# Cross-attention and feed-forward kernel: moving the attention scores of a tile from the end of one gate stage to the start of the next, with a new order of start-up work

## The chip, the cores and the metric

The kernel runs on one core of a Trainium2 chip. The metric is the device time of one execution in microseconds (us); the median of three runs is given for the kernel before. One execution was also recorded by the hardware profiler, and every row below is from that record. Its engines are TensorE (PE; its weight loads are PEld), VectorE (DVE), ScalarE (ACT), GpSimd (POOL) and SyncE (SP), which issues all transfers.

## The reference

The input is 32 sequences of 128 tokens with width 256, a context of 32 x 128 x 512, and a 0/1 mask of the tokens. All numbers are float32.

```python
x = x + xattn(ctx, layernorm(x), mask, mask, W_src, b_src, W_tgt, b_tgt, W_out, b_out)
x = x + ffn(layernorm(x), w1, s1, w2, s2, h1, t1, h2, t2, w3, s3)

# xattn(src, tgt): 8 heads of 32
k, v = split((src @ W_src.T + b_src) * mask)
q = (tgt @ W_tgt.T + b_tgt) * mask
attn = softmax(where(mask == 0, -inf, q @ k.T / sqrt(32)))
out = concat(tgt, attn @ v) @ W_out.T + b_out

# ffn(x): hidden width 1024; each w holds only -1, 0 and 1, and s is a scale for each output column
h = silu((x @ w1.T) * s1) * ((x @ w2.T) * s2)
h = gelu((h @ h1.T) * t1)
h = gelu((h @ h2.T) * t2)
out = (h @ w3.T) * s3
```

## The kernel before, in words

A tile is two sequences (256 tokens), and there are 16 tiles. Each engine runs a program of its own, written out by hand, and they meet only at semaphores: there is no planner, and the order of the lines is the order of the work on that engine. All weights stay on the chip. The tokens of the feed-forward part are split into a high half and a low half (`hi`, `lo`), so that each product with an exact weight is two fast passes.

The loop over tiles is pipelined over four of them. While `f` is in the feed-forward part, tile `a = f + 1` is in attention, tile `n = f + 2` is projected to keys, queries and values, and tile `m = f + 3` is loaded and normalised. In one turn of the loop TensorE does two parts:

- `gates_part` (line 623): four quarters of the gate and up products (`gate_up`), then the transposes, `project_k`, `project_q`, `project_v` and the `scores` of tile `n`.
- `middle_part` (line 640): quarters 4 to 11 of the two hidden layers (`middle`), with `attend(a)` and `out_proj(a)` ahead of quarter 8 and `transpose_x2(a)` ahead of quarter 10, and then `ffn_out`.

The scores lie in PSUM (`S`, four banks). VectorE adds the mask and copies them to SBUF (`mask_scores`, line 911, one call for each sequence `j`), takes the row maximum (`row_max`, line 918), and ScalarE takes the exponentials (`exps`, line 742). VectorE then divides by the sums (`normalise`, line 926) and turns 32 x 32 blocks (`turn_blocks`, line 939); SP writes the result to DRAM and loads it back in another order (`turn_p`, line 290), first for `j = 0`, then for `j = 1`, and `attend` (line 496) waits for those loads. VectorE also turns the products in PSUM into `g` (`gate_times_up`, line 999), splits them into halves (`split`, line 1008), and adds bias and mask to the keys (`bias_mask_k`, line 877), whose bank `G[1]` `project_v` writes next: it waits for `kT_ready` (line 423). `gate_up` waits for the `g` of two quarters earlier (line 574), `project_v(1)` for the third quarter of tile 0 (line 425).

At the start the large weights arrive in 22 chunks of 512 KB, and `s3`, the scale of the last layer, after them (line 344). Each chunk is looked at (are the low 16 bits of every weight zero?) by ScalarE, VectorE or GpSimd, as `on_act`, `on_dve` and `on_pool` say, and GpSimd then casts it (`cast`, line 1205). When all looks are summed, a flag sends every engine's later work down the fast branch (`all_exact`) or the general one. GpSimd's casts wait for steps of tile 0 (`h_ready`, `probs_ready`), so that they are spread over it.

Of the kernel before, what the change touches and what calls it, by code (L numbers as in the profile page):

```python
# [15 lines left out]
KD, KC, KH = D // P, DC // P, HID // P  # L16
# [5 lines left out]
EARLY = 2 * KD  # L22
# [17 lines left out]
def program(nc, x, ctxT, mask_row, mask_col, wsT, wvT, wtT, woT, b_cols, b_v, b_out, w1T, w2T, h1T, h2T,  # L40
            w3T, s_cols, s3, out):
    st = ExitStack()
    with st:
# [188 lines left out]
        chunks = [(src[:, k:k + CH // W.shape[2], :], raw[:, k:k + CH // W.shape[2], :], W[:, k:k + CH // W.shape[2], :])  # L232
                  for src, raw, W in big for k in range(0, W.shape[1], CH // W.shape[2])]
        assert len(chunks) == CHUNKS
        on_act = [0, 1, 2, 3, 4, 5, 10, 11, 12, 13, 14, 15, 16, 17, 20, 21]
        on_dve = [6, 7, 18, 19]
        on_pool = [8, 9]

        def wait_x(engine, a):

# [27 lines left out]
        def _(sp):  # L268
# [87 lines left out]
            with sp.If(all_exact):  # L356
                sp.sem_inc(raw_loaded, 80)
            with sp.Else():
                sp.wait_ge(chunk_cast, EARLY + KH)
                sp.wait_ge(up_done, at("up_done", 0, 4))  # L360
                sp.wait_ge(raw_loaded, 32)
                for src, raw, _ in big[:3]:
                    sp.dma_start(raw[:], src).then_inc(raw_loaded, 16)
                sp.wait_ge(chunk_cast, CHUNKS)
                for src, raw, _ in big[3:]:
                    sp.dma_start(raw[:], src).then_inc(raw_loaded, 16)
            load_mask_col(2)
            tile(0, 1, 3)
# [10 lines left out]
        def _(pe):  # L379
# [200 lines left out]
            def middle(f, q, half, general):  # L580

                W, hi, lo = ((H1, H1_raw), hAh, hAl) if q < 8 else ((H2, H2_raw), hBh, hBl)
                if half == 0 and q in (4, 8) and isinstance(f, int) and f == 0:
                    pe.wait_ge(chunk_cast, EARLY + (q // 4) * KH)
                    if q == 8 and general:
                        pe.wait_ge(raw_loaded, 112)
                if half == 0 and q == 4:
                    pe.wait_ge(sil_ready, at("sil_ready", f, KH))
                elif half == 0 and q == 5:
                    pe.wait_ge(g_ready, at("g_ready", f, KH))  # L590
                elif half == 0:
                    pe.wait_ge(gelu_ready, at("gelu_ready", f, 2 * (q - 5)))
                m = 2 * (q % 4) + half

                def ready(k):
                    if m == 0 and k % 2 == 0:
                        pe.wait_ge(h_ready, at("h_ready", f, q - 4 + k // 2 + 1))

                ins = ffn_group(F[q % 2][:, half, :], W, slice(m * P, (m + 1) * P), hi, lo, general, ready)
                if half:  # L600
                    ins.then_inc(mid_done, 1)
# [21 lines left out]
            def gates_part(f, a, n, general):  # L623

                first = isinstance(f, int) and f == 0
                for q in range(4):
                    gate_up(f, q, general)
                    if first and q == 0:
                        scores(1)
                if first:  # L630
                    project_v(1)
                if n is not None:
                    transposes_x(n)
                    project_k(n, 0)
                    project_k(n, 1)
                    project_q(n)
                    project_v(n)
                    scores(n)

            def middle_part(f, a, general):  # L640

# [49 lines left out]
            with pe.If(early_exact):  # L691
                pe.wait_ge(chunk_cast, EARLY)
                first_gates(False)
                pe.wait_ge(flag_ready, 2)
                all_exact = pe.value_load(flag[0:1, 1:2], min_val=0, max_val=1)
                with pe.If(all_exact):
                    tiles(False)
                with pe.Else():
                    pe.wait_ge(raw_loaded, 80)
                    tiles(True)  # L700
            with pe.Else():
                pe.wait_ge(raw_loaded, 32)
                first_gates(True)
                pe.wait_ge(raw_loaded, 80)
                tiles(True)


# [1 line left out]
        def _(act):  # L709
# [83 lines left out]
            def tile(f, a, n):  # L793

                first = isinstance(f, int) and f == 0
                for q in range(4):
                    silu(f, q)
                    if first:
                        look((on_act[6:7], on_act[7:9], on_act[9:10], on_act[10:13])[q])
                if n is not None:  # L800
                    copy_xnT(n)
                if first:
                    look(on_act[13:16])
                if a is not None:
                    exps(a, 0)
                    exps(a, 1)
# [39 lines left out]
        def _(dve):  # L846
# [181 lines left out]

            def scale_out(f, j):
                dve.wait_ge(out_done, at("out_done", f, j + 1))  # L1030
                if j == 0 and isinstance(f, int) and f == 0:
                    dve.wait_ge(s3_loaded, 16)
                dve.wait_ge(stored[j], at("stored", f - 1, 16))
                V.tensor_tensor(y[:, j, :], F[j][:, 0, :], s3_bc[:], ALU.mult).then_inc(scaled[j], 1)

# [20 lines left out]
            def tile(f, a, n, m):  # L1056

                first = isinstance(f, int) and f == 0
                keep_residual(f)
                gate_times_up(f, 0)  # L1060
                if first:
                    mask_scores(1, 0)
# [3 lines left out]
                gate_times_up(f, 1)  # L1066
                split(f, 1)
                gate_times_up(f, 2)
                if first:
                    row_max(1, 0)  # L1070
                    ln1_apply(2)
                gate_times_up(f, 3)
                split(f, 2)
                split(f, 3)
                if first:
                    bias_v(1)
                if first:
                    mask_scores(1, 1)
                    row_max(1, 1)
                    for c in on_dve[2:]:  # L1080
                        look(c)
                if n is not None:
                    bias_mask_k(n)
                if first:
                    count_low_bits(1, CHUNKS)
                if n is not None:
# [11 lines left out]
                    turn_blocks(a, 1)  # L1098
                for q in range(4, 8):
                    split(f, q)  # L1100
                if n is not None:
                    mask_scores(n, 0)
                    row_max(n, 0)
                if a is not None:
                    residual_ln2_stats(a)
                    ln2_apply(a)
# [1 line left out]
                split(f, 9)  # L1108
                if a is not None:
                    x2_lo(a)  # L1110
                if n is not None:
                    mask_scores(n, 1)
                split(f, 10)
                if m is not None:
                    ln1_stats(m)
                    ln1_apply(m)
                split(f, 11)
                if n is not None:
                    row_max(n, 1)
                scale_out(f, 0)  # L1120
                scale_out(f, 1)
                add_residual(f, 0)
# [30 lines left out]
            mask_bias(1)  # L1153
            look(on_dve[1])
            dve.wait_ge(scales_loaded, 16)
            tile(0, 1, 2, 3)
            with dve.Fori(1, TILES - 3) as i:
                tile(i, i + 1, i + 2, i + 3)
# [6 lines left out]
        def _(pool):  # L1165
# [67 lines left out]
            inverse_std1(1)  # L1233
            inverse_std2_0(0)
            inverse_std2_0(1)
            pool.wait_ge(x2_ready, at("x2_ready", 0, 2))
            for n in on_pool:
                look(n)
            pool.wait_ge(h_ready, at("h_ready", 0, 1))
            cast(EARLY)  # L1240
            inverse_std1(2)
            cast(EARLY + 1)
            pool.wait_ge(h_ready, at("h_ready", 0, 2))
            for n in range(EARLY + 2, EARLY + 4):
                cast(n)
            pool.wait_ge(h_ready, at("h_ready", 0, 4))
            for n in range(EARLY + 4, EARLY + KH):
                cast(n)
            add_bias(1)
            sum_low_bits(1)  # L1250
            pool.wait_ge(probs_ready, at("probs_ready", 1, 2))
            for n in range(EARLY + KH, CHUNKS - 2):
                if n % 2 == 0:
                    pool.wait_ge(h_ready, at("h_ready", 0, 5 + (n - EARLY - KH) // 2))
                cast(n)
            for n in range(CHUNKS - 2, CHUNKS):
                cast(n)
            tile(1, 2, 3)
            with pool.Fori(2, TILES - 2) as a:
# [42 lines left out]
```

## Time and profile before

| | us |
|---|---|
| median of 3 runs | 944.22 |
| lowest, highest | 942.88, 945.78 |
| the profiled execution | 945.78 |
| its span | 944.0 |
| PE busy, of the span | 922.1 (98%) |
| DVE busy | 595.1 (63%) |
| ACT busy | 388.7 (41%) |
| POOL busy | 75.3 (8%) |

The span goes from the first to the last instruction of the record; the execution's own time is 1.8 us longer. The page puts 90% of the chain that ended last on PE.

### The profile page before, as it was taken

How to read it: one execution, taken by the hardware profiler on the slowest of the kernel's cores; microseconds unless marked ns; L12 is line 12 of the kernel's file. 1: busy time of each engine (PE TensorE's matmuls, PEld its weight loads, DVE VectorE, ACT ScalarE, POOL GpSimd, SP SyncE). 2: the span in 40 equal slices, each digit the busy share in tenths (PEclk: the TensorE clock that was granted, in tenths of full speed). 3: DMA queues.
4: the chain of work that ended last, by engine and by line, in shares of the span. 5: the costliest groups of instructions: out<-in, count | busy, mean ns of one | idle time of the engine just before them, and what ended most of it. 6: DMA issues, size and time to landing. Idle time of an engine off the chain costs nothing.

```text
span 944.0 us, 20775 instructions
## 1 busy us (share of the span) xinstructions
PE 922.1 (98%) x7716; PEld 878.8 (93%) x7716; DVE 595.1 (63%) x1148; ACT 388.7 (41%) x1075; POOL 75.3 (8%) x101
## 2 busy tenths in 40 slices
PE   7899999999999999999999999999999999998998
PEld 6788999999999999999999999999999999997998
DVE  4875757657575684757657575685757657565353
ACT  5762442526235253442526235253442526235231
POOL 3335001000010100001000010100001000000000
PEclk9989999999999999999999999999999999999999
DMA  8913030210303012030210303012030210202000
GB/s 322 368 47 96 13 118 17 90 44 11 117 22 116 12 56 83 11 117 14 85 52 11 117 22 113 14 54 84 12 117 11 91 48 11 89 12 90 1 12 13
DMA packets 51435, 64.51 MB, mean 68 GB/s; under 512 B 6736, under 2 KB 43984, under 8 KB 51408
## 3 DMA queue, kind: packets, MB, share of 16 engines
q1 hardware_dynamic: 51408, 64.15, 20.8%
q8 instruction: 17, 0.28, 0.1%
q14 instruction: 10, 0.08, 0.0%
HBM read 44.21 MB, written 19.92 MB: 68 GB/s over the span
## 4 chain that ended last, share of the span: by engine, by line
PE 90%; DVE 3%; ACT 3%; DMA 2%; issue 1%; SPq 1%; POOL 0%; DVEq 0%; ACTq 0%; POOLq 0%
PE F L541 53%; PE F L619 6%; PE G L525 6%; PE G L541 6%; PE G L428 5%; PE G L404 5%; PE G L415 3%; ACT pr L747 2%; PE S L443 2%; DMA p_dram<-pb 2%; PE G L508 2%; PE G L390 1%; PE G L533 1%; SPq L295 1%; DMA pr<-p_dram 1%
## 5 line engine op out<-in xcount | busy, mean ns | idle before, releaser
L727 ACT ACTIVATE g<-F,scols 128x256 f32<-128x256 f32 x256 | 107.2, 471 | 343.8 <-PE F L541 343.6
L541 PE MATMUL F<-hBh,H 128*128 128x256 f32 x1024 | 244.7, 283 | 0.8 <-DVE hBl L1026 0.8
L541 PE MATMUL F<-hAh,H 128*128 128x256 f32 x1024 | 242.3, 280 | 2.7 <-DVE hAl L1026 2.3
L541 PE MATMUL F<-hBl,H 128*128 128x256 f32 x1024 | 240.5, 279 | 0.0
L541 PE MATMUL F<-hAl,H 128*128 128x256 f32 x1024 | 240.1, 280 | 0.0
L541 PEld LDWEIGHTS F<-hAh,H 128*128 128x128 f32 x1024 | 191.6, 187 | 5.8 <-DVE hAl L1026 3.1
L541 PEld LDWEIGHTS F<-hBl,H 128*128 128x128 f32 x1024 | 193.3, 189 | 0.4
L541 PEld LDWEIGHTS F<-hAl,H 128*128 128x128 f32 x1024 | 193.4, 189 | 0.0
L541 PEld LDWEIGHTS F<-hBh,H 128*128 128x128 f32 x1024 | 191.9, 187 | 1.4 <-DVE hBl L1026 1.0
L1024 DVE CAST hBh<-g 128x512 fp32r<-128x512 f32 x64 | 28.0, 437 | 141.0 <-ACT g L727 141.0
L1024 DVE CAST hAh<-g 128x512 fp32r<-128x512 f32 x128 | 55.0, 430 | 77.7 <-ACT g L727 76.6
L747 ACT ACTIVATE pr<-pr,nmx 128x128 f32<-128x128 f32 x256 | 98.8, 387 | 1.8 <-DVE nmx L924 1.6
L1026 DVE TENSOR_TENSOR hAl<-g,hAh 128x512 fp32r<-128x512 f32 x128 | 88.6, 692 | 4.4
L541 PE MATMUL F<-x2h,W 128*128 128x256 f32 x256 | 61.5, 281 | 1.8 <-DVE g L1005 1.8
L541 PE MATMUL G<-x2h,W 128*128 128x256 f32 x256 | 61.4, 281 | 0.0
L541 PE MATMUL F<-x2l,W 128*128 128x256 f32 x256 | 61.3, 278 | 0.0
L619 PE MATMUL F<-W,hAl 128*128 128x256 f32 x256 | 61.2, 281 | 0.0
L619 PE MATMUL F<-W,hAh 128*128 128x256 f32 x256 | 61.2, 280 | 0.0
L541 PE MATMUL G<-x2l,W 128*128 128x256 f32 x256 | 61.2, 278 | 0.0
L1182 POOL TENSOR_TENSOR rs<-ve,neg_half 128x2 f32<-128x2 f32 x15 | 10.4, 691 | 616.5 <-DVE ve L984 616.5
L404 PE MATMUL G<-cT,WK 128*128 128x256 f32 x240 | 54.4, 379 | 0.4 <-DVE vb L899 0.4
L727 ACT ACT_TABLE_LOAD x16 | 20.5, 1283 | 79.2 <-PE F L541 79.1
(134 smaller groups left out, 1460.7 us busy)
## 6 DMA issues: line engine op xcount, KB each, us to landing
p_dram<-pb SPq DMA_DIRECT2D x30, 512.0 KB, 3.4
pr<-p_dram SPq DMA_DIRECT2D x120, 128.0 KB, 2.6
H_raw<-h SPq DMA_DIRECT2D x16, 512.0 KB, 11.3
cT<-ctx_t SPq DMA_DIRECT2D x15, 512.0 KB, 3.4
out<-y SPq DMA_DIRECT2D x32, 128.0 KB, 1.7
x_in<-x_t SPq DMA_DIRECT2D x15, 256.0 KB, 2.7
W_raw<-w SPq DMA_DIRECT2D x6, 512.0 KB, 9.1
mrow<-mask_row SPq DMA_DIRECT2D x15, 128.0 KB, 3.3
```

The lines of the kernel that those rows point to most:

```text
L404: ins = mm(G[1][:, c * T:(c + 1) * T], WK[:, k, c * P:(c + 1) * P], cT_of(a)[:, k, :], start=k == 0, stop=k == KC - 1)
L415: ins = mm(q_bank(a)[:, c * T:(c + 1) * T], WQ[:, k, c * P:(c + 1) * P], xnT[:, k, :], start=k == 0, stop=k == KD - 1)
L428: ins = mm(v_bank(a)[:, j * D:(j + 1) * D], cT_of(a)[:, k, j * P:(j + 1) * P], WV[:, k, :], start=k == 0, stop=k == KC - 1)
L443: ins = mm(S[:, r, j, c, :], qT[rows, c, j * P:(j + 1) * P], kT[rows, c, j * P:(j + 1) * P], start=True, stop=True)
L508: ins = mm(to.rearrange("p (t b) -> p t b", t=ROWS), v[:, j, h * DH:(h + 1) * DH], pT[j][:, :, r * KD + c, :], start=True, stop=True)
L525: ins = mm(G[1][:, j * D:(j + 1) * D], lhsT, WO[:, k, :], start=k == 0, stop=k == 2 * KD - 1)
L541: return mm(bank, W[0][:, k, cols], part[:, k, :], start=first, stop=last)
L619: ins = mm(F[j][:, 0, :], lhsT, W3[:, k, :], start=first, stop=last)
L727: fn(g[:, q % 2, m, :], F[q % 2][:, m, :], ACT.Gelu, scale=scols[:, col:col + 1]).then_inc(gelu_ready, 1)
L747: ins = fn(pr[j][:, r, c, :], pr[j][:, r, c, :], ACT.Exp, bias=nmx[:, j, h:h + 1], scale=SCALE, accum_out=den[:, j, h:h + 1])
L1024: V.tensor_copy(hi[:, pair, :], g[:, q % 2, :, :]).then_inc(hi_ready, 1)
L1026: V.tensor_tensor(lo[:, pair, :], g[:, q % 2, :, :], hi[:, pair, :].bitcast(F32), ALU.subtract).then_inc(h_ready, 1)
```

## The change

It changes the following, all of it order and waits; no arithmetic is added or removed.

- `scores` of a tile is issued at the head of `gates_part`, one turn later than before: tile `a`, not tile `n`. In tile 0 `scores(1)` stays where it was, and `scores(2)` is now at the head of tile 1. VectorE's `mask_scores` and `row_max` move from the middle stage of the turn before into the gate stage.
- The chunks are looked at by other engines (ScalarE 15 instead of 16, VectorE 5 instead of 4, GpSimd the chunks 19 and 21 instead of 8 and 9), and ScalarE's looks stand at other places in tile 0.
- GpSimd computes `inverse_std1(2)` before its two looks, and its 18 later casts have one wait (`h_ready` of the third split of tile 0) instead of seven.
- VectorE waits for `s3` ahead of tile 0 instead of at its first use in `scale_out`.
- In the general branch, the transfers of the unrounded weights are issued together.

```diff
--- before.py
+++ after.py
@@ -232,9 +232,9 @@
-        on_act = [0, 1, 2, 3, 4, 5, 10, 11, 12, 13, 14, 15, 16, 17, 20, 21]
-        on_dve = [6, 7, 18, 19]
-        on_pool = [8, 9]
+        on_act = [0, 1, 2, 3, 4, 5, 8, 9, 10, 11, 12, 13, 14, 15, 16]
+        on_dve = [6, 7, 17, 18, 20]
+        on_pool = [19, 21]
...
@@ -623,6 +618,8 @@ TensorE, gates_part
                 first = isinstance(f, int) and f == 0
+                if a is not None and not first:
+                    scores(a)
                 for q in range(4):
                     gate_up(f, q, general)
...
@@ -635,7 +632,6 @@
                     project_k(n, 1)
                     project_q(n)
                     project_v(n)
-                    scores(n)
...
@@ -796,11 +792,13 @@ ScalarE, tile
                     silu(f, q)
                     if first:
-                        look((on_act[6:7], on_act[7:9], on_act[9:10], on_act[10:13])[q])
+                        look(on_act[6 + q:7 + q])
+                if first:
+                    look(on_act[10:12])
                 if n is not None:
                     copy_xnT(n)
                 if first:
-                    look(on_act[13:16])
+                    look(on_act[12:15])
...
@@ -1028,8 +1026,6 @@ VectorE, scale_out
-                if j == 0 and isinstance(f, int) and f == 0:
-                    dve.wait_ge(s3_loaded, 16)
...
@@ -1057,6 +1053,8 @@ VectorE, tile
                 keep_residual(f)
+                if a is not None and not first:
+                    mask_scores(a, 0)
                 gate_times_up(f, 0)
                 if first:
                     mask_scores(1, 0)
@@ -1066,21 +1064,25 @@
                 gate_times_up(f, 1)
                 split(f, 1)
                 gate_times_up(f, 2)
+                if a is not None:
+                    row_max(a, 0)
                 if first:
-                    row_max(1, 0)
                     ln1_apply(2)
                 gate_times_up(f, 3)
                 split(f, 2)
                 split(f, 3)
                 if first:
                     bias_v(1)
+                if a is not None:
+                    mask_scores(a, 1)
                 if first:
-                    mask_scores(1, 1)
                     row_max(1, 1)
                     for c in on_dve[2:]:
                         look(c)
                 if n is not None:
                     bias_mask_k(n)
+                if a is not None and not first:
+                    row_max(a, 1)
...
@@ -1098,9 +1100,6 @@
                 for q in range(4, 8):
                     split(f, q)
-                if n is not None:
-                    mask_scores(n, 0)
-                    row_max(n, 0)
                 if a is not None:
                     residual_ln2_stats(a)
...
@@ -1108,15 +1107,11 @@
                     x2_lo(a)
-                if n is not None:
-                    mask_scores(n, 1)
                 split(f, 10)
...
                 split(f, 11)
-                if n is not None:
-                    row_max(n, 1)
                 scale_out(f, 0)
...
@@ -1153,6 +1148,7 @@ VectorE, start
             dve.wait_ge(scales_loaded, 16)
+            dve.wait_ge(s3_loaded, 16)
             tile(0, 1, 2, 3)
...
@@ -1233,27 +1229,17 @@ GpSimd, start
             inverse_std2_0(1)
-            pool.wait_ge(x2_ready, at("x2_ready", 0, 2))
+            inverse_std1(2)
             for n in on_pool:
                 look(n)
-            pool.wait_ge(h_ready, at("h_ready", 0, 1))
-            cast(EARLY)
-            inverse_std1(2)
-            cast(EARLY + 1)
-            pool.wait_ge(h_ready, at("h_ready", 0, 2))
-            for n in range(EARLY + 2, EARLY + 4):
+            pool.wait_ge(h_ready, at("h_ready", 0, 3))
+            for n in range(EARLY, EARLY + 6):
                 cast(n)
-            pool.wait_ge(h_ready, at("h_ready", 0, 4))
-            for n in range(EARLY + 4, EARLY + KH):
+            sum_low_bits(1)
+            for n in range(EARLY + 6, EARLY + KH):
                 cast(n)
             add_bias(1)
-            sum_low_bits(1)
-            pool.wait_ge(probs_ready, at("probs_ready", 1, 2))
-            for n in range(EARLY + KH, CHUNKS - 2):
-                if n % 2 == 0:
-                    pool.wait_ge(h_ready, at("h_ready", 0, 5 + (n - EARLY - KH) // 2))
-                cast(n)
-            for n in range(CHUNKS - 2, CHUNKS):
+            for n in range(EARLY + KH, CHUNKS):
                 cast(n)
             tile(1, 2, 3)
```

## Rows read from the trace of the kernel before

**Rows 1.** Waits of the whole span: engine, line, waited for, us, times, longest us.

```profile
PE G L508 <- DMA pr<-p_dram: 4.1, 2, 2.7
PE G L428 <- DVE g L1005: 1.6, 1, 1.6
```

**Rows 2.** Windows: one loop turn; us, busy of PE, PEld, DVE, ACT, POOL, PEclk, DMA, GB/s.

```profile
162.90:219.60 56.70, 56.70 (x483) 54.38 (x482) 36.80 (x72) 23.17 (x65) 2.83 (x4) 1.00 0.18 58
```

**Rows 3.** The chain that ended last, same turn: start us, us, what.

```profile
162.96 1.87 PE G L541 x16
...
176.05 3.45 PE G L428 x16
...
180.61 15.14 PE F L541 x128
```

**Rows 4.** Timeline of PE, same turn: start us, us, instruction.

```profile
175.89 3.62 PE L428 MATMUL G<-WV,cT 128*128 128x256 f32 x16
```

**Rows 5.** Timeline of DVE, same turn: start us, us, instruction, idle before.

```profile
165.05 0.88 DVE L1005 SCALAR_TENSOR_TENSOR g<-G,scols,sil 128x256 f32<-128x256 f32 x2 [0.42 <-PE G L541]
...
170.56 0.88 DVE L1005 SCALAR_TENSOR_TENSOR g<-F,scols,sil 128x256 f32<-128x256 f32 x2 [0.68 <-PE F L541]
...
174.36 0.87 DVE L883 SCALAR_TENSOR_TENSOR kT<-G,bcols,mrow 128x256 f32<-128x256 f32 x2 [0.81 <-PE G L404]
...
179.70 0.69 DVE L899 TENSOR_TENSOR vb<-G,bv_bc 128x512 f32<-128x512 f32 x1 [1.37 <-PE G L428]
```

**Rows 6.** Timeline of SP, same turn: the loads of `j = 1`.

```profile
190.34 1.73 SPq L295 DMA_DIRECT2D pr<-p_dram  x4
```

**Rows 7.** DMA issues from 190 to 192.2 us: engine, xcount, KB each, us to landing.

```profile
pr<-p_dram SPq DMA_DIRECT2D x4, 128.0 KB, 2.7
```

**Rows 8.** Timeline of SP at the start.

```profile
33.55 0.58 SPq L344 DMA_DIRECT2D s_bc<-s  x1
```

**Rows 9.** DMA issues from 33.5 to 34 us.

```profile
s_bc<-s SPq DMA_DIRECT2D x1, 128.0 KB, 15.9
```

**Rows 10.** Timeline of DVE in tile 0.

```profile
39.60 0.41 DVE L852 COPY res<-x 128x512 f32<-128x512 f32 x1
...
40.72 1.21 DVE L916 TENSOR_TENSOR pr<-S,mbias 128x1024 f32<-128x1024 f32 x1
...
45.11 1.22 DVE L1024 CAST hAh<-g 128x512 fp32r<-128x512 f32 x1
...
46.97 0.87 DVE L1005 SCALAR_TENSOR_TENSOR g<-G,scols,sil 128x256 f32<-128x256 f32 x2
47.76 1.21 DVE L920 TENSOR_REDUCE mx<-pr 128x8 f32<-128x1024 f32 x1
...
49.09 0.73 DVE L869 TENSOR_SCALAR xn<-x_in,mv,rs 128x256 f32<-128x256 f32 x2
```

**Rows 11.** Timeline of POOL in tile 0: its looks, and a cast.

```profile
34.61 3.98 POOL L1203 CROSS_LANE_REDUCE low_bits<-H_raw 128x1 f32<-128x1024 uint16 x2 [1.90 <-DVE x2l L969]
...
45.01 1.04 POOL L1211 CAST H<-H_raw 128x1024 fp32r<-128x1024 f32 x1
```

**Rows 12.** Timeline of PE in tile 0: the values of tiles 1 and 2.

```profile
47.99 6.16 PE L428 MATMUL G<-WV,hBh_raw 128*128 128x256 f32 x16 [1.62 <-DVE g L1005]
...
60.69 3.69 PE L428 MATMUL G<-WV,cT 128*128 128x256 f32 x16 [0.25 <-DVE kT L883]
```

**Rows 13.** Windows in tile 0.

```profile
48.00:50.00 2.00, 2.00 (x5) 1.65 (x6) 1.97 (x5) 0.76 (x2) 1.14 (x2) 0.50 0.13 43
```

**Rows 14.** The chain that ended last, tile 14, the last one with attention.

```profile
843.04 1.87 PE G L541 x16
...
854.99 0.21 DVE rden L928
...
856.48 1.26 DVE pb L943
...
871.28 0.64 PE G L508 x16
```

More of the change, by code:

```diff
@@ L358, in _ @@
             with sp.Else():
-                sp.wait_ge(chunk_cast, EARLY + KH)
+                sp.wait_ge(chunk_cast, CHUNKS)
                 sp.wait_ge(up_done, at("up_done", 0, 4))
                 sp.wait_ge(raw_loaded, 32)
[L362 to L365, printed above, removed]
+                for src, raw, _ in big:
                     sp.dma_start(raw[:], src).then_inc(raw_loaded, 16)
@@ L584, in middle @@
                     pe.wait_ge(chunk_cast, EARLY + (q // 4) * KH)
-                    if q == 8 and general:
-                        pe.wait_ge(raw_loaded, 112)
                 if half == 0 and q == 4:
@@ L698, in _ @@
                 with pe.Else():
-                    pe.wait_ge(raw_loaded, 80)
+                    pe.wait_ge(raw_loaded, 112)
                     tiles(True)
@@ L703, in _ @@
                 first_gates(True)
-                pe.wait_ge(raw_loaded, 80)
+                pe.wait_ge(raw_loaded, 112)
                 tiles(True)
```

## The prediction

> **What bounds the kernel now.** The page comes first: PE is busy for 98% of the span and holds 90% of the chain that ended last. Then the windows of one loop turn: PE is busy for 56.70 of 56.70 us, VectorE for 36.80 [rows 2]. The reader is to see that a loop turn has no idle time on PE to win back, and that nothing else may come late. Third the waits: all that PE waited for is small. `attend` waited for the loads of the probabilities twice, 4.1 us in all, 2.7 us of it once [rows 1], which is in tile 14 [rows 14], and the other 1.4 us in tile 0; `project_v(1)` waited 1.6 us for `g`. Last the timelines of VectorE and PE: one loop turn, to see how much room VectorE has in the gate stage, where work is added [rows 3 to 5], and tile 0, where the order of everything changes [rows 8 to 13]. The branch that this input takes is the fast one: the page shows only 22 transfers of large weights (16 and 6 of 512 KB), so what the change does to the general branch costs nothing.
>
> **The start.** The wait for `s3` now stands ahead of tile 0 on VectorE. SP issues that transfer at 33.55 [rows 8] and it takes 15.9 us to land [rows 9], so it is there at 49.45; the order and time of the issues ahead of it are not changed. VectorE started tile 0 at 39.60 [rows 10]. So it starts 9.9 us later. Queued behind the waiting instruction is all of VectorE's tile 0, `gate_times_up(0, 0)` first, whose `g` releases PE's up product of quarter 2: PE stands for about as long. The price of this step is all of the 9.9 us, as VectorE went on without a gap from 39.60 to the third `g` at 46.97, which released `project_v(1)` at 47.99 [rows 10, 12].
>
> To this GpSimd adds something. Before, its cast at 45.01, 1.04 us long, met VectorE's CAST of 45.11, and that took 1.22 us in place of the 0.41 to 0.43 of its kind: it ended at 46.33, 0.28 after GpSimd's [rows 10, 11]. Now the two looks stand where that cast was, behind `inverse_std1(2)`, and two looks take 3.98 us without a gap [rows 11]. They run from 54.9 to 58.9. The same CAST, due at 55.0, ends at 59.2 if it waits for both and at 57.2 if it gets in between them. No row shows VectorE getting in between two GpSimd operations that follow at once; I take 59.2, and keep 57.2 for the range. Against 46.33 that is +12.8 (or +10.8).
>
> The Trainium skill bears on this (SBUF — State Buffer, SBUF: two separate sides): the port pair that the two engines share is an exclusive lock, held for the whole instruction, and it is needed by VectorE's two-port modes and also by its operations with two SBUF inputs when GpSimd reads SBUF. The stretched CAST agrees for the first kind; no row of before shows the second kind meeting GpSimd. By this rule the subtraction behind the CAST has two SBUF inputs and would wait for the second look even where the CAST slipped in, so the low end of 57.2 would drop out and the sum stays.
>
> From there all of tile 0 hangs on `project_v(1)`, then `transposes_x(2)`, `copy_xnT(2)`, `exps(1)` on ScalarE, and the two rounds through DRAM, to `attend(1)`, which already was 1.4 us late. It moves by 12.8 as long as `project_v(1)` takes what it took. That was 6.16 us at a granted clock of 0.50, the lower level of 1.2 GHz, right behind PE's two waits [rows 12, 13]; `project_v(2)` took 3.69. PE will have stood for longer in between, so I take the low clock again; if the high one is back, 2.5 us are saved. The other edits of tile 0 lie beside this: ScalarE's early looks run while VectorE waits; the third look of VectorE, 1.2 us by the row of its like [rows 10], delays `bias_mask_k(2)` and with it `project_v(2)`, but the scores of tile 2 (1.1 us on PE) have left the same stretch, and PE meets the 1.4 us wait of `attend` anyway. GpSimd's last two casts of H1 follow the flag count and take 2.1 us, beside `project_v(2)` with its 3.7; if they were not hidden, under 1 us would show, and that too in front of `attend`'s wait. SP stands at the second flag in the meantime; `turn_p` behind it needs `pb` only later. The ten later casts, no longer paced, take some 10.4 us at 1.04 each [rows 11], and the quarters of PE ahead of the first that needs H2 take 15.14 [rows 3]. Start: **+12.8**, from +8.3 (the CAST slips in, high clock) to +13.5.
>
> **The loop turns, tiles 1 to 13.** The scores take 180.61 - 176.05 - 3.45 = 1.11 us of PE [rows 3]. They go from behind `project_v` to the head of the turn, so the sum of PE's work stays, and everything up to `project_v` is 1.11 later. VectorE gets into its gate stage two `mask_scores` and, ahead of `bias_mask_k`, one `row_max`. A `mask_scores` is 1.21, of which the next instruction overlaps 0.08 (46.97 + 0.87 against 47.76), so 1.14; a `row_max` is 49.09 - 47.76 = 1.33 [rows 10]. The first mask falls into the gap before `g` of quarter 0, 0.42 idle plus the 1.11 of the scores: it fits. The other two make 2.47. In their way are the gaps of 0.68 before the last `g` and 0.81 before `kT` [rows 5], with the overlap of 0.08 each 1.65. So the keys are 0.82 later against PE than before. `kT` ended at 174.36 + 0.87 = 175.23, and `project_v` started at 175.89 [rows 4, 5]; a semaphore takes 0.15 (an estimate from tile 0, where `project_v(2)` started 0.25 after PE was free for it, released by `kT`) [rows 12], which leaves 0.51. It is short by 0.31 us in each of 13 turns: **+4.0**. The bounds are 0 (VectorE fits after all) and 0.7 a turn, 9 us, should each moved step cost its full 1.22 to 1.39 with no overlap.
>
> Next late would be `attend`. `bias_v(n)` follows `project_v`, now 1.11 + 0.31 = 1.42 later than 179.70 [rows 5], and the turned blocks and both rounds through DRAM follow it. The four loads of `j = 1` were issued from 190.34 over 1.73 us [rows 6] and the last landed 2.7 after its issue [rows 7], at about 194.3. `attend` comes at 180.61 + 15.14 = 195.75 [rows 3], its second half 0.5 later. Of nearly 2.0 us of room, plus 0.3 by which PE is later, 1.4 are used; 0.8 are left. The second `row_max` now stands after `bias_mask_k`, at 177.2, so the maximum is there at 178.5, and the eight exponentials of `exps(a, 1)`, 0.39 each by the page, end near 181.7; the second `normalise` starts only at 183. Taking mask and maximum out of the middle stage gains nothing, since PE waited for nothing there.
>
> **Tile 14.** Here no projections follow the gates, so the attention chain is bare. The block turn of `j = 0` ended at 856.48 + 1.26, 14.7 after the turn's start at 843.04, and the chain runs from it over DRAM to `attend` at 871.28 [rows 14]. Now: VectorE ended its splits 173.55 - 162.96 = 10.59 after the start of a turn (0.81 ahead of `kT`) [rows 3, 5]; plus 1.11 for the scores, plus 1.33 - 0.76 for the first `row_max`, is 12.27 (0.76 is the gap of 0.68 with its overlap); plus 1.22 and 1.33 for mask and maximum of `j = 1`, 14.82; plus the 856.48 - 854.99 = 1.49 of the normalising and 1.26 of the turn, 17.6 (a little less, as this tile's waits are constants: 17.5). **+2.8**, all of it on PE, which is already waiting; from +1.5 to +4. It contains the 1.11 that the scores of tile 15 take there, and in exchange tile 0 has lost one set of scores in front of a wait.
>
> **Sum.** 12.8 + 4.0 + 2.8 = 19.6 us on the profiled execution's 945.78, or 965.4. That execution was the slowest of three, 1.6 over the median; on the median of 944.22 it makes 963.8, and I say 964.
>
> **The rivals.**
> - *The start costs less.* The CAST gets in between the looks, and the clock is up again for `project_v(1)`: 944.2 + 8.3 + 4.0 + 2.8 = 959. For it: PE has work between its waits; against it: before, PE waited less and was at the low clock all the same. Chance 0.16.
> - *The loop hides its new work.* VectorE's deficit of 0.31 is a difference of small gaps; if it is none, 944.2 + 12.8 + 2.8 = 960. Chance 0.12.
> - *`attend` becomes the bound of every turn.* If the attention chain is 1.8 us later than I make it, the 0.8 of room is gone and 1 us a turn is added: 964 + 13 = 977. The longer queue of VectorE speaks for it, the 0.8 against. Chance 0.09.
> - *The other side: the `s3` wait finds its transfer done.* Place: VectorE at 39.60. It decides from a landing before that time. Then tile 0 is cleaner than before, as no cast stretches the CAST (0.8) and `project_v(1)` may run at the high clock (2.5), while the start of the loop has room for the masks: 944.2 - 3.3 + 2.8 = 943.7, no change. Against it stands the landing of 49.45, with 512 KB chunks ahead of it that land at 49 too. Chance 0.03.
>
> **How the numbers follow.** The forecast has 0.60, its own range being 958 to 970. The whole range of 955 to 971 takes in the two cheaper cases and leaves out the `attend` case, the last rival and tails. 0.3% is 2.8 us, about what a measurement can tell. All cases but the last are slower by far more: slower 0.97, within 0.3% 0.02, faster 0.01.
>
> **What would show it.** VectorE's copy of `res` in tile 0 starts near 49.5, after a wait for the transfer of `s3`; a CAST near 55 lasts about 4 us beside two GpSimd looks; `project_v(1)` starts near 60.8 and takes 6 us; `project_v` waits for `kT` by some 0.3 us in each turn, and the turn is 57.0 us instead of 56.7; `attend` waits in tiles 0 and 14 alone, in the latter for over 2 us. A `res` at 39.6 would make it all wrong, and turns of 58 us or more would show that the room of `attend` was mis-sized.

## The result and the profile after

The changed kernel took 978.7 us, median of four runs (977.43 to 979.86), against 943.66 us for the kernel before, measured beside it. The ratio is 1.037, with a 95% interval from 1.0355 to 1.0386: it is slower by 35 us. The forecast was 964 us, with a range up to 971: the sign was right, and the forecast growth of 20 us was somewhat over half of the measured 35. The profiled execution took 977.45 us with a span of 975.7; that of the kernel before was 945.78 with 944.0.

First the page of the changed kernel: its busy times, then three of the 40-slice rows (PE and its granted clock, in tenths, and VectorE).

```profile
PE 930.3 (95%) x7716; PEld 884.4 (91%) x7716; DVE 605.8 (62%) x1149; ACT 389.5 (40%) x1073; POOL 75.5 (8%) x101
...
PE   7667899999999999999999999999999999999998
...
DVE  4499284664847567484756748475684847557352
...
PEclk9879799999999999999999999999999999999999
```

PE's busy time has grown by 8.2 us of the 31.7 that the span has grown by, and its idle time by 23.5, so most of it is waits. In the first five slices (24 us each) PE is thin. The waits of the whole span say for what (engine, line, waited for, us in total, times, longest us):

```profile
DVE res L850 <- issue: 11.2, 1, 11.2
PE G L505 <- DMA pr<-p_dram: 11.0, 3, 5.0
...
PE G L538 <- DVE g L1003: 9.5, 1, 9.5
...
PE G L425 <- DVE kT L881: 6.0, 13, 1.8
...
PE G L425 <- DVE g L1003: 3.9, 1, 3.9
```

`attend` waited for the loads 4.1 us before [rows 1], now 11.0; `project_v` (L425) now waits for the keys (`kT`) 13 times, once in tile 0 and in twelve of the thirteen turns behind it. In a sum of places, with the chain that ended last of both kernels: tile 1 starts at 129.06 instead of 106.29, 22.8 us later. From there to tile 14 the changed kernel takes 744.95 us instead of 736.75, 8.2 more: the turns of tiles 1 to 12 take 57.33 to 57.38 instead of 56.67, and that of tile 13 takes 56.90. In tile 14, from the start of the turn to the second half of `attend` is 30.6 instead of 28.2, 2.4 us. That is 33.4. What follows is 1.6 us shorter than before, as `out_proj` ran at the high clock this time (3.65 us against 5.34). These make 31.8, and the spans differ by 31.7.

These rows of the chain of the changed kernel carry the first two (start us, us, what), from the `scores` of tiles 1, 2, 3, 13 and 14:

```profile
129.06 1.10 PE S L440 x32
130.16 2.08 PE G L538 x16
...
186.39 1.10 PE S L440 x32
...
243.72 1.10 PE S L440 x32
...
817.11 1.10 PE S L440 x32
...
874.01 1.10 PE S L440 x32
```

**The start, up to `project_v(1)`, came as forecast.** VectorE in tile 0, in the timeline of the changed kernel (answers [rows 10]):

```profile
49.76 0.43 DVE L850 COPY res<-x 128x512 f32<-128x512 f32 x1 [11.16 <-issue]
...
55.29 1.98 DVE L1022 CAST hAh<-g 128x512 fp32r<-128x512 f32 x1
57.31 2.21 DVE L1024 TENSOR_TENSOR hAl<-g,hAh 128x512 fp32r<-128x512 f32 x1
59.44 0.86 DVE L1003 SCALAR_TENSOR_TENSOR g<-G,scols,sil 128x256 f32<-128x256 f32 x2
...
75.20 13.50 DVE L929 TENSOR_TENSOR pr<-pr,rden 128x1024 f32<-128x1024 f32 x1
```

GpSimd in the same stretch (answers [rows 11]):

```profile
55.17 2.13 POOL L1199 CROSS_LANE_REDUCE low_bits<-H_raw 128x1 f32<-128x1024 uint16 x1
57.16 1.99 POOL L1199 CROSS_LANE_REDUCE low_bits<-W_raw 128x1 f32<-128x1024 uint16 x1
64.20 6.54 POOL L1207 CAST H<-H_raw 128x1024 fp32r<-128x1024 f32 x6 [5.05 <-DVE hAl L1024]
74.09 0.32 POOL L1187 CROSS_LANE_REDUCE most<-low_most 128x1 f32<-128x1 f32 x1 [3.35 <-DVE low_most L1046]
74.36 2.00 POOL L1207 CAST H<-H_raw 128x1024 fp32r<-128x1024 f32 x2
76.34 1.40 POOL L1174 TENSOR_TENSOR xb<-hBh_raw,bo_bc 128x256 f32<-128x256 f32 x2
77.70 7.95 POOL L1207 CAST H<-H_raw 128x1024 fp32r<-128x1024 f32 x8
85.60 2.02 POOL L1207 CAST W<-W_raw 128x1024 fp32r<-128x1024 f32 x2
```

The transfer of `s3`, which SP issued at 33.36 (DMA issues, us to landing), and then `project_v(1)` in the timeline of PE:

```profile
s_bc<-s SPq DMA_DIRECT2D x1, 128.0 KB, 16.3
```

```profile
60.45 5.53 PE L425 MATMUL G<-WV,hBh_raw 128*128 128x256 f32 x16 [3.94 <-DVE g L1003]
```

The transfer landed at 49.66, and VectorE took up tile 0 at 49.76 (forecast 49.5). The CAST got in between the two looks, and the subtraction behind it then waited for the second one: together 4.2 us where such a pair takes 1.1, and the next `g` is at 59.44 (forecast 59.8). The rule of the Trainium skill that the prediction cites (SBUF — State Buffer, SBUF: two separate sides), had it this way for an operation with two SBUF inputs, and this trace agrees: 2.21 us against 0.69.

**Then comes what the forecast did not have.** The last row of VectorE is the first `normalise` of tile 1. It takes 1.22 us when alone; here it stands in the trace for 13.50, from 75.20 to 88.70. GpSimd's train (a run of operations without a pause) of two casts, two additions and ten casts lasts from 74.36 to 87.62. The end of the one is the end of the other plus 1.1. VectorE's whole queue stood behind it, `turn_blocks(1, 0)` above all, and with it both rounds through DRAM and `attend(1)`. PE waited 4.95 and 4.15 us for the two loads, and with these waits TensorE was at the lower clock (granted clock 0.50 from 96 to 108 us): `out_proj(1)`, in the chain of the changed kernel, took 5.93 us instead of 3.65 before.

```profile
102.89 1.08 PE G L505 x16
103.97 5.93 PE G L522 x16
```

### The profile page after: what moved, and what is told of

The parts are those of the page before. It is cut to its first block, busy times and chain, and to the rows that moved or that the text cites. A ratio compares the mean times of both kernels' runs of the same rounds, so it can differ in the third digit from the quotient of the medians.

```text
span 975.7 us, 20755 instructions
## 1 busy us (share of the span) xinstructions
PE 930.3 (95%) x7716; PEld 884.4 (91%) x7716; DVE 605.8 (62%) x1149; ACT 389.5 (40%) x1073; POOL 75.5 (8%) x101
## 4 chain that ended last, share of the span: by engine, by line
PE 76%; DVE 8%; issue 5%; DMA 2%; DVEq 1%; SPq 1%; ACT 0%; ACTq 0%
PE F L538 49%; PE F L614 6%; PE G L522 6%; PE G L538 6%; PE G L425 5%; DVE g L1003 2%; DVE mx L918 2%; PE S L440 2%; PE G L505 2%; DMA p_dram<-pb 1%; DVE hAh L1022 1%; DVE kT L881 1%; PE G L530 1%; SPq L295 1%; DMA pr<-p_dram 1%
## 5 line engine op out<-in xcount | busy, mean ns | idle before, releaser
L538 PE MATMUL F<-hAh,H 128*128 128x256 f32 x1024 | 244.8, 284 | 2.9 <-DVE hAl L1024 2.8
L743 ACT ACTIVATE pr<-pr,nmx 128x128 f32<-128x128 f32 x256 | 99.0, 387 | 23.0 <-DVE nmx L922 22.8
L1024 DVE TENSOR_TENSOR hAl<-g,hAh 128x512 fp32r<-128x512 f32 x128 | 90.9, 710 | 4.4
L538 PE MATMUL G<-x2h,W 128*128 128x256 f32 x256 | 64.2, 289 | 9.5 <-DVE g L1003 9.5
L716 ACT ACTIVATE sil<-G,scols 128x256 f32<-128x256 f32 x64 | 26.9, 471 | 81.7 <-PE G L538 72.6
L538 PEld LDWEIGHTS G<-x2h,W 128*128 128x128 f32 x256 | 48.6, 190 | 11.4 <-DVE g L1003 9.7
```

What stands on the lines that cost most here:

```text
L538: return mm(bank, W[0][:, k, cols], part[:, k, :], start=first, stop=last)
L716: fn(sil[:, p % 4, :], gate_bank[:, p % 2, :], ACT.Silu, scale=scols[:, p:p + 1]).then_inc(sil_ready, 1)
L743: ins = fn(pr[j][:, r, c, :], pr[j][:, r, c, :], ACT.Exp, bias=nmx[:, j, h:h + 1], scale=SCALE, accum_out=den[:, j, h:h + 1])
L1024: V.tensor_tensor(lo[:, pair, :], g[:, q % 2, :, :], hi[:, pair, :].bitcast(F32), ALU.subtract).then_inc(h_ready, 1)
```

## The experiments

Each experiment ran on the same chip as the kernel before, beside it, and experiments are compared by their ratio to it. One per cent is 9.4 us. An operation of VectorE is called held when it stands in the trace for longer than it takes alone, while GpSimd works.

**e1_paced: the pauses of the last ten casts restored in the changed kernel.**

```diff
             add_bias(1)
-            for n in range(EARLY + KH, CHUNKS):
-                cast(n)
+            pool.wait_ge(probs_ready, at("probs_ready", 1, 2))
+            for n in range(EARLY + KH, CHUNKS - 2):
+                if n % 2 == 0:
+                    pool.wait_ge(h_ready, at("h_ready", 0, 5 + (n - EARLY - KH) // 2))
+                cast(n)
+            for n in range(CHUNKS - 2, CHUNKS):
+                cast(n)
```

> The changed kernel, but GpSimd's last ten casts wait again for probs_ready(1, 2) and for h_ready of tile 0, as before. Theory A (a VectorE operation with two SBUF inputs cannot begin while GpSimd has its next operation ready, and the casts without pauses held the first normalise of tile 1 for 12 us): that normalise takes 1.2 us again, tile 1 starts about 10 us earlier, and the kernel is 9 to 11 us faster than the changed one, near 969 us. Rival B (the extra 10 us of tile 0 come from the later flag, the third look of VectorE, or the start as a whole): no more than 1 us of difference, near 978 us.

Measured: 967.37 us, ratio 1.0246 (1.0226 to 1.0267), against 1.037: 11.7 us of the 35 are back. Rival B fell. The `normalise` in e1 (timeline of VectorE, then of GpSimd):

```profile
76.16 3.63 DVE L929 TENSOR_TENSOR pr<-pr,rden 128x1024 f32<-128x1024 f32 x1
```

```profile
75.32 2.00 POOL L1207 CAST H<-H_raw 128x1024 fp32r<-128x1024 f32 x2
77.30 1.40 POOL L1174 TENSOR_TENSOR xb<-hBh_raw,bo_bc 128x256 f32<-128x256 f32 x2
86.00 2.02 POOL L1207 CAST H<-H_raw 128x1024 fp32r<-128x1024 f32 x2 [7.29 <-issue]
```

It still takes 3.63 us: it is held over the second cast and both additions, and ends 1.1 behind the last of them, where GpSimd now stops. This much is covered by the wait for ScalarE's `scale_v`. Of the 11.7 us, 9.0 are the earlier landing of the loads, counted from `project_v(1)`. The other 2.7 are TensorE's clock: the second half of `attend` and `out_proj` in the chain of e1 take 0.64 and 3.65 us, against 1.08 and 5.93.

```profile
95.50 3.65 PE G L522 x16
```

**e2_one_gap: a single wait ahead of the train.**

```diff
             add_bias(1)
+            pool.wait_ge(probs_ready, at("probs_ready", 1, 1))
             for n in range(EARLY + KH, CHUNKS):
                 cast(n)
```

> The changed kernel with one wait ahead of the last ten casts, for the first normalise of tile 1 (probs_ready(1, 1)). Theory A: the first normalise is free after GpSimd's add_bias, near 79 us, but the second one then meets the same train of casts and is held for some 8 us; its way through DRAM has room of about 4 us, so 3 to 5 us of the 10 come back, near 974 us. Rival C (only an operation that is at the head of the queue when the train starts is held, a later one gets in between two casts): 9 to 10 us come back, near 969 us.

Measured: 967.33 us, ratio 1.0233 (1.0216 to 1.025), as fast as e1. Here my own theory A missed: the second `normalise` met the same ten casts and was held for less than one of them (timeline of VectorE):

```profile
76.83 3.59 DVE L929 TENSOR_TENSOR pr<-pr,rden 128x1024 f32<-128x1024 f32 x1
...
82.49 2.09 DVE L929 TENSOR_TENSOR pr<-pr,rden 128x1024 f32<-128x1024 f32 x1
```

So casts without pauses are not enough to keep VectorE out, and the time is near the one that rival C names. In the changed kernel, too, a subtraction and a small product got in between casts of the six from 64.20.

**e3_s3_late: the wait for `s3` back at its first use, in the changed kernel.**

```diff
-            dve.wait_ge(s3_loaded, 16)
             tile(0, 1, 2, 3)
...
             def scale_out(f, j):
                 dve.wait_ge(out_done, at("out_done", f, j + 1))
+                if j == 0 and isinstance(f, int) and f == 0:
+                    dve.wait_ge(s3_loaded, 16)
```

> The changed kernel with the wait for s3 back in scale_out. Theory (the wait holds VectorE's tile 0 for 9.9 us and puts it against GpSimd's two looks, 3.1 us more): project_v(1) starts near 48 us, as in the kernel before, and the kernel is 11 to 13 us faster than the changed one, near 967 us; the normalise of tile 1 is still held by the casts. Rival (the start is bound by the chunks and the flag, whatever VectorE waits for): under 3 us.

Measured: 965.83 us, ratio 1.0232 (1.0215 to 1.0249): 13 us come back. `project_v(1)` started at 46.32, 14.1 earlier than in the changed kernel and 1.7 earlier than before, and took 3.69 us. The `normalise` was held again, 63.50 to 76.99, 13.49 us. The two prices of the start are separate, and this one is near the forecast 12.8.

**e4_before_unpaced: only the pauses taken out of the kernel before** (the reverse of e1's edit).

> The kernel before, with the waits ahead of GpSimd's last ten casts taken out and nothing else. Theory A: the casts run without a pause from 61 to 71 us, the first normalise of tile 1, due at 63.1, ends near 72.5, and the kernel is 5 to 6 us slower than before, near 949.5 us. Rival B (a two-input operation loses at most one cast, 1 us): within 1.5 us of before.

Measured: 949.33 us, ratio 1.0044 (1.0028 to 1.0061), 4.2 us slower. The `normalise`, in the timeline of VectorE of e4:

```profile
66.09 9.00 DVE L931 TENSOR_TENSOR pr<-pr,rden 128x1024 f32<-128x1024 f32 x1
```

GpSimd's ten casts ran from 64.11 to 74.02. Taking out the pauses alone, with none of the other edits, brings the holding into the kernel before; it costs less than the forecast 5 to 6 us. The `normalise` came 2.0 us after the start of the train, so rival C of e2, by which only an operation at the head of the queue when the train starts is held, fell too.

**e5_train_from_exp: the same ten casts, but released by a wait.** In place of no wait as in e4:

```diff
+            pool.wait_ge(exp_ready, at("exp_ready", 1, 1))
             for n in range(EARLY + KH, CHUNKS):
                 cast(n)
```

> The kernel before, with GpSimd's last ten casts in one train that starts when the first exponentials of tile 1 are done (exp_ready(1, 1)), which is also what the first normalise waits for. Theory D (what decides is how the train stands against the operation when it comes: this phase differs from that of e4): the normalise gets in between two casts, takes 2 to 3 us, and the kernel is within 1.5 us of before. Theory E (the first normalise is held by any train, since something about it or about what ScalarE does beside it lets GpSimd win each time): it takes 10 to 11 us, and the kernel is 6 to 9 us slower than before, near 952 us.

Measured: 945.57 us, ratio 0.9999 (0.9984 to 1.0014). The first `normalise` came 0.2 us into the train and took 1.91 us. So it is not the operation itself (theory E fell), and a train of ten casts costs nothing in this place.

**e6_normalise_late: e4 with `normalise(1, 0)` made to wait for all exponentials of the tile.**

```diff
+                if first:
+                    dve.wait_ge(exp_ready, at("exp_ready", 1, 2))
                 if a is not None:
                     normalise(a, 0)
```

> e4 (last ten casts unpaced from 64 us), with the first normalise of tile 1 made to wait until ScalarE has done all exponentials of that tile (near 69 us), the train of casts then still running for 5 us. Theory F (ScalarE's exponentials beside it are what keeps the normalise from getting in): it is done near 71 us, after one cast at most, and the kernel is 1 to 2 us slower than before. Theory E (the operation itself, or the train): held until the casts end at 74, like in e4, near 949.5 us.

Measured: 949.17 us, ratio 1.0039 (1.0023 to 1.0055). VectorE's timeline:

```profile
65.61 6.04 DVE L931 TENSOR_TENSOR pr<-pr,rden 128x1024 f32<-128x1024 f32 x1
```

The train ran from 60.66 to 70.58. The operation came in the middle of it, after the exponentials, and was still held over the five casts that were left: theory F fell. It came 0.02 us after the start of a cast; the second `normalise` of e2 came 0.03 after one and got in. The phase against the single cast (theory D) doesn't tell the two sorts apart either.

What was left as a difference: in the changed kernel, e1, e2's first, e3, e4 and e6 GpSimd did the cross-lane reduce of the flag and went from it straight into the casts. In e5 and at e2's second `normalise` a wait stood in between.

**e10_gap_behind_reduce: e4 with a pause behind the reduce.**

```diff
             add_bias(1)
             sum_low_bits(1)
+            pool.wait_ge(flag_ready, 2)
             for n in range(EARLY + KH, CHUNKS):
                 cast(n)
```

> e4 (the kernel before, last ten casts unpaced) with GpSimd waiting for the second flag between its cross-lane reduce of the flag and those casts, so that it stands for about 1 us and the train starts near 62 us; the first normalise of tile 1 comes near 63 us, in the middle of it. So far the normalise was held to the end of the train wherever the train followed on that reduce without a pause (the changed kernel, e3, e4, e6), and got in after one cast where a wait stood in between (e2's second, e5). Theory G (the pause, or what it ends, lets VectorE in): the normalise takes about 2 us and the kernel is within 1.5 us of before. Theory H (chance of the phase, or the length of the train): held, 5 to 6 us slower than before.

Measured: 945.2 us, ratio 1.0006 (0.9989 to 1.0022): no slower than before, as theory G had it. GpSimd's pause is 0.71 us, and the `normalise` came 1.0 into the train and took 2.11 (timelines of GpSimd and of VectorE):

```profile
61.60 0.32 POOL L1191 CROSS_LANE_REDUCE most<-low_most 128x1 f32<-128x1 f32 x1 [3.22 <-DVE low_most L1050]
62.63 9.92 POOL L1211 CAST H<-H_raw 128x1024 fp32r<-128x1024 f32 x8 [0.71 <-DVE flag L1054]
```

```profile
63.61 2.11 DVE L931 TENSOR_TENSOR pr<-pr,rden 128x1024 f32<-128x1024 f32 x1
```

**e11_reduce_at_head: e5, which cost nothing, with one more reduce at the head of the train.**

```diff
             pool.wait_ge(exp_ready, at("exp_ready", 1, 1))
+            Gp.tensor_reduce(most_again[:], low_most[:, 1:2], AX.C, ALU.max).then_inc(again, 1)
             for n in range(EARLY + KH, CHUNKS):
                 cast(n)
```

(The declarations of `most_again` and `again` are left out.)

> e5 (train of casts released by exp_ready(1, 1), which was not slower than before) with one more cross-lane reduce of 0.3 us right behind that wait, at the head of the train; its result is not used. Theory I (it is the cross-lane reduce at the head that makes the train close up against VectorE): the normalise is held for about 10 us and the kernel is 6 to 9 us slower than before. Theory J (a reduce changes nothing, only a pause ahead of the train counts): the normalise takes about 2 us, within 1.5 us of before.

Measured: 951.82 us, ratio 1.007 (1.0043 to 1.0098), 6.6 us slower. The reduce takes 0.31 us, and this is what it does (timelines of GpSimd and of VectorE):

```profile
63.26 0.31 POOL L1254 CROSS_LANE_REDUCE most_again<-low_most 128x1 f32<-128x1 f32 x1 [1.44 <-ACT pr L749]
63.52 7.93 POOL L1213 CAST H<-H_raw 128x1024 fp32r<-128x1024 f32 x8
71.40 2.02 POOL L1213 CAST W<-W_raw 128x1024 fp32r<-128x1024 f32 x2
```

```profile
63.46 11.04 DVE L933 TENSOR_TENSOR pr<-pr,rden 128x1024 f32<-128x1024 f32 x1
```

Theory I stands and J fell. That another short GpSimd operation in the place of the reduce would do the same is not ruled out: none was tried. There is a second sign to read: eight casts last 7.93 to 7.95 us where VectorE is kept out and 9.79 to 9.98 where it gets in, which fits their waiting for it in turn.

**e7_loop_only: only the move of `scores`, `mask_scores` and `row_max`, in the kernel before.** The edits of `gates_part` and of VectorE's `tile` as in the change, no others.

> The kernel before with only the move of scores, mask_scores and row_max (TensorE's gates_part and VectorE's tile); the looks, the casts and the wait for s3 as before. Theory: each of the 13 turns grows from 56.67 to 57.33 us as in the changed kernel, 8.6 us, and tile 14 by 2.4 us, of which the lower TensorE clock behind the longer wait may add or give 1.7: 9 to 13 us over before, near 955.5 us. Rival (the turns are longer only through what the start leaves behind): under 2 us.

Measured: 958.08 us, ratio 1.0118 (1.0081 to 1.0154), 11.1 us slower. The twelve turns of the loop are again 57.3 to 57.4 us, and that of tile 13 is 56.90. The move alone carries about a third of the loss. The three shares of e3, e1 and this one, 13.0, 11.7 and 11.1 us, add up to 35.8, against the 35 of the whole change.

**e9_k_first: in the changed kernel, the second `mask_scores` behind `bias_mask_k`.**

```diff
-                if a is not None:
-                    mask_scores(a, 1)
                 if first:
+                    mask_scores(1, 1)
                     row_max(1, 1)
...
                 if n is not None:
                     bias_mask_k(n)
                 if a is not None and not first:
+                    mask_scores(a, 1)
                     row_max(a, 1)
```

> The changed kernel with mask_scores(a, 1) behind bias_mask_k instead of ahead of it, from tile 1 on. Theory (of the 0.66 us that a turn grew, 0.36 is project_v waiting for the keys, and 0.30 is one more change of kind of matmul on TensorE, fast passes to scores and back): the wait goes, the turn is 57.0 us, and the kernel is 4 to 5 us faster than the changed one, near 974 us. Rival (all of the 0.66 is VectorE): the turn is 56.7 us and 8.5 us come back, near 970 us.

Measured: 971.92 us, ratio 1.0266 (1.0232 to 1.03), 9.8 us under the changed kernel by the ratios, each with its own uncertainty. The spans of the two profiled executions differ by 5.3 us only: the turns give 7.2, the start and tile 14 (a write to DRAM of 4.74 us instead of 3.89 there) take 1.8 back. The chain of e9 shows the turn more sharply than the times do (two turns):

```profile
129.69 1.10 PE S L440 x32
...
186.44 1.10 PE S L440 x32
...
243.18 1.10 PE S L440 x32
```

A turn is 56.75 us. So 0.58 of the 0.66 us was VectorE's keys coming late, and 0.08 is left for another change of kind of matmul or anything else. I had expected 0.36 and 0.30: the wait as the profile prints it (0.36) is smaller than what the turn loses by it. It is counted from the end of the matmul before, and without a wait `project_v` starts 0.17 ahead of that end (e9: 200.73, where `project_q` ends at 200.90).

**e8_writes_first: a version to beat both.** In the kernel before, SP issues both writes of the probabilities before it waits for the first.

```diff
-                    turn_p(a, 0)
-                    turn_p(a, 1)
+                    write_p(a, 0)
+                    write_p(a, 1)
+                    turn_p(a, 0)
+                    turn_p(a, 1)
```

(`write_p` is the first wait and the first transfer of `turn_p`, which keeps the rest.)

> The kernel before, with SP writing both halves of the probabilities to DRAM before it waits for the first write and issues the loads. Meant to beat both. The second write no longer waits behind the loads of the first (75.66 against pb ready at 71.3 in tile 0, 863.76 against 860.8 in tile 14): the loads of j = 1 land 2 to 4 us earlier, the waits of attend (4.1 us in two tiles) go, and with the second one the lower TensorE clock behind it (1.7 us): 3 to 5.5 us faster than before. Rival (the writes share the DMA engines and the first loads come later by as much): within 1.5 us.

Measured: 941.46 us, ratio 0.9954 (0.9938 to 0.997), 4.3 us faster than before: the fastest kernel of this study, and the rival fell. `attend` no longer waits for a transfer in any tile, and behind it in tile 14 `out_proj` takes 3.65 us instead of 5.34.

## Why the prediction was right, and where it was wrong

**The start up to `project_v(1)`: right.** The landing of `s3` set it; `project_v(1)` started at 60.45 (forecast 60.8). It took 5.53 us, between the two clock cases (granted clock 0.50 from 60 to 64 us, 0.95 in the next two). The way there was other than the prediction's own sum had it: the CAST got in and the subtraction waited, which the prediction had named as the second way to nearly the same time. e3 showed the price by itself.

**The later casts: this step failed.** The prediction weighed the ten casts that had lost their pauses against PE's need for H2, and found them covered. It put what they hold back on VectorE at nothing, though two paragraphs earlier it had priced the looks against a CAST. Its one sentence on two-input operations, with the rule of the Trainium skill behind it, was used for the splits only and not for `normalise`, which has two SBUF inputs and is on the way to `attend`. Even with that, the price of one cast, 1.04 us, would have been too small. In e4 the `normalise` takes 9.00 us and in the changed kernel 13.50. Against e1 this term is 11.7 us of the 35, 2.7 of it by TensorE's lower clock behind the longer waits. No rival of the prediction had it.

**The loop turns: right mechanism, mis-sized.** Forecast 0.31 us a turn, measured 0.66 in tiles 1 to 12, of which e9 puts 0.58 on the keys. The term that was too small is the `row_max` ahead of them. I took 1.33 us from tile 0 [rows 10]; in a turn of the loop it is 1.60, from 194.54 to 196.14 (timeline of VectorE, changed kernel):

```profile
194.54 1.21 DVE L918 TENSOR_REDUCE mx<-pr 128x8 f32<-128x1024 f32 x1
195.88 0.17 DVE L922 TENSOR_SCALAR nmx<-mx 128x8 f32<-128x8 f32 x1
196.14 0.88 DVE L1003 SCALAR_TENSOR_TENSOR g<-F,scols,sil 128x256 f32<-128x256 f32 x2
...
825.07 1.21 DVE L918 TENSOR_REDUCE mx<-pr 128x8 f32<-128x1024 f32 x1
826.32 0.17 DVE L922 TENSOR_SCALAR nmx<-mx 128x8 f32<-128x8 f32 x1
826.42 0.88 DVE L1003 SCALAR_TENSOR_TENSOR g<-F,scols,sil 128x256 f32<-128x256 f32 x2
```

The instructions are as long as in tile 0; what has grown is between them. The last three rows are of tile 13, which VectorE's program runs behind its loop, with the same order of instructions: there the distance is 1.35, the profile shows no wait of `project_v` for the keys, and the turn is 56.90 us, against the forecast 57.0. e7 shows the same in its tile 13 (1.35 and 56.90). So the 0.25 comes and goes with VectorE's loop. That its semaphore values, computed in registers, are the cause is my reading and not tested. Over the 13 turns the term was sized at 4.0 and measured 8.2.

**`attend` in the turns: right.** The room of 0.8 us held; only tiles 0 and 14 wait for the loads, tile 0 now for those of both halves.

**Tile 14: right.** 2.4 us against the forecast 2.8; PE's wait there is 1.94 us, a little under the "over 2 us" that was to show it. Not forecast was that the end of the kernel got 1.7 us of it back from TensorE's clock. Before, PE had stood for 2.7 us ahead of `attend`'s second half, and the clock fell to the lower level, 0.55 and 0.60 on average from 872 to 876; after the change PE stood for the 1.94 us, and the clock was 1.00 throughout.

**The rivals.** None of them happened. Of the first, one condition came true, the CAST between the looks, but the subtraction took back what it saved. In the loop the error was to the other side than its rival had it. With the `normalise` and the loop's true term the prediction's sum would be 12.8 + 10 + 8.2 + 2.8, or 34, against the 35 measured; the 10 is the length of the ten later casts [rows 11]. That it fits so well is in part luck, as the held `normalise` cost 9.0 us in waits and 2.7 in TensorE's clock.

## What to carry to other kernels

When a wait is taken from in front of GpSimd work, list what VectorE will do while it runs, and not only who needs its result. Keep a wait, or other idle time, between a cross-lane reduce and a run of GpSimd operations if a two-input operation of VectorE is on the path. A duration that was read in straight-line code isn't yet the duration in a loop: read the distance between starts in the loop itself. Where one queue issues a write, a wait and its loads in sequence for two halves, put both writes first.

## What the runs showed of the hardware

- A VectorE operation with two SBUF inputs was kept out over up to fourteen GpSimd operations in a row, 13.50 us, and not just for the one that was running. It happened in eight kernels (the changed one, e3, e4, e6, e9 and e11 to the end of the train; e1 and e2's first over three operations) where the run followed directly on a cross-lane reduce, and in none where GpSimd had stood in between (e2's second, e5, e10: 1.91 to 2.11 us). e10 switched it off by a wait, and e11 on by a reduce, one instruction each. Why the reduce does this stays open.
- Not everything is kept out. The reciprocal ahead of the `normalise`, with one SBUF input, took its usual 0.20 us within the trains of e4 and e6. The CAST at 55.29 of the changed kernel, with one SBUF input too, came during one look (also a cross-lane reduce) and got in ahead of the next. Whether a CAST is kept out by a train of casts behind a reduce stays open: none met one.
- It needs neither the exponentials of ScalarE beside it (e6) nor a particular phase against the single cast (e2 against e6).
- The clock of TensorE behind a wait in the same place of tile 14 differed: it was at the lower level behind waits of 2.72 us (before) and 3.23 (e7), and at the higher one behind 3.02 (e9), 2.45 (e10) and 1.94 (the changed kernel). In `out_proj` it is worth 1.7 us there. What decides stays open.
